# TensorE's order around the first eleven maximum units: one other item behind each unit, fillers behind the first three

**Profile.** How to read it: one execution, slowest core, us unless ns; L and a number is a source line. 1 busy time by engine, 2 the same in 40 slices (tenths; PEclk the granted TensorE clock), 3 DMA queues, 4 the chain that set the end, 5 groups by cost and what they waited for, 6 DMA issues and landing times.

```text
span 280.1 us, 6183 instructions; the slowest of 8 cores (278.3 to 280.1 us)
## 1 busy us (share of the span) xinstructions
PE 250.8 (90%) x2356; PEld 134.7 (48%) x2357; DVE 223.5 (80%) x372; ACT 198.5 (71%) x403; POOL 42.4 (15%) x81
## 2 busy tenths in 40 slices
PE   7848999899999999999888878889999999989975
PEld 3415412222322223233443636776777777768854
DVE  4764979999999999910168889899999999997652
ACT  2552427798998989888655363796887888848983
POOL 3000010110100101190002033303023031130000
PEclk9995959999999999999999999999999999999998
DMA  6365210171452410000005001000011010110000
GB/s 158 96 226 154 79 33 0 29 235 49 133 120 65 137 47 5 20 7 8 0 0 133 23 0 40 2 0 4 2 38 42 0 40 10 30 42 2 0 22 24
DMA packets 12396, 14.37 MB, mean 51 GB/s; under 512 B 2753, under 2 KB 9225, under 8 KB 12361
## 3 DMA queue, kind: packets, MB, share of 16 engines
q1 hardware_dynamic: 11935, 13.71, 17.6%
q10 hardware_dynamic: 432, 0.27, 0.5%
HBM read 8.11 MB, written 2.85 MB: 39 GB/s over the span
## 4 chain that ended last, share of the span: by engine, by line
DVE 40%; PE 36%; ACT 13%; issue 7%; DMA 3%; POOL 0%; SPq 0%; ACTq 0%; DVEq 0%; POOLq 0%
DVE half_max L1517 25%; PE big L728 4%; PE big L715 3%; PE big L924 2%; DVE top L1647 2%; PE big L970 2%; PE big L872 2%; DMA wmod<-in_L_wmod 2%; PE big L672 2%; PE big L901 2%; PE big L681 2%; PE big L951 2%; PE big L1002 1%; ACT probs L1242 1%; PE big L1019 1%
## 5 line engine op out<-in xcount | busy, mean ns | idle before, releaser
L1517 DVE TENSOR_REDUCE half_max<-big 128x2 f32<-128x1024 f32 x80 | 92.2, 1219 | 8.4 <-PE big L672 8.4
L1242 ACT ACTIVATE probs<-big 128x512 f32<-128x512 f32 (+1 forms) x160 | 79.9, 557 | 14.0 <-PE big L715 12.4
L715 PE MATMUL big<-q_stack,k_stack 51*128 51x512 bf16 (+1 forms) x256 | 47.8, 291 | 2.1 <-DMA q_stack<-max_rows 1.5
L672 PE MATMUL big<-k_stack,q_stack 48*128 48x512 bf16 x160 | 42.1, 405 | 3.5 <-DVE half_max L1517 3.5
L728 PE MATMUL big<-probs,v_slots 128*16 128x290 f32 x512 | 43.3, 412 | 0.3 <-ACT probs L1242 0.2
L413 POOL TENSOR_TENSOR turn_sin<-unit,table 128x512 f32<-128x512 f32 x19 | 24.7, 1318 | 99.8 <-DVE unit L1618 99.8
L715 PEld LDWEIGHTS big<-q_stack,k_stack 51*128 51x128 bf16 x256 | 14.3, 94 | 35.7 <-ACT probs L1242 31.0
L872 PE MATMUL big<-wqkv,x_in 128*128 128x512 f32 x40 | 19.2, 602 | 2.5 <-DVE unit L1618 2.2
L728 PEld LDWEIGHTS big<-probs,v_slots 128*16 128x16 f32 x512 | 8.6, 94 | 23.7 <-issue 19.7
L672 PEld LDWEIGHTS big<-k_stack,q_stack 48*128 48x128 bf16 x160 | 9.1, 94 | 11.8 <-DVE half_max L1517 5.8
L970 PE MATMUL big<-heads_t,wout 128*128 128x128 f32 (+1 forms) x80 | 11.2, 283 | 3.2 <-ACT heads_t L1360 3.2
(11 more groups left out here) (184 smaller groups left out, 457.8 us busy)
## 6 DMA issues: line engine op xcount, KB each, us to landing
v_mix<-v_aug SPq DMA_DIRECT2D x20, 130.0 KB, 2.3
wqkv<-in_L_ffn_wqkv SPq DMA_DIRECT2D x2, 768.0 KB
k_stack<-k_rows SPq DMA_DIRECT2D x12, 96.0 KB
k_rows<-parts SPq DMA_DIRECT2D x2, 384.0 KB, 3.3
q_stack<-q_rows SPq DMA_DIRECT2D x12, 60.0 KB
w<-in_L_ffn_w SPq DMA_DIRECT2D x1, 682.0 KB
rope<-in_rope SPq DMA_DIRECT2D x1, 640.0 KB
x_tok<-in_x SPq DMA_DIRECT2D x2, 256.0 KB, 4.7
```

The costliest lines, as they stand in the source:

```text
L672: mm = nc.tensor.matmul(ring[t % 2][:, a, :], q_stack[rows, p, q * P:(q + 1) * P], k_stack[rows, p, half * CH:(half + 1) * CH], start=True ...
L715: mm = nc.tensor.matmul(ps_score[at % BANKS][:, cols], k_stack[rows, p, kt * P:(kt + 1) * P], q_stack[rows, p, own], start=True, stop=True)
L1242: nc.scalar.activation(dst, src, ACT.Exp, scale=ATT_SCALE).then_inc(bank_read, 1)
L1517: nc.vector.tensor_reduce(half_max[:, p % 2, half, :, q], ring[t % 2][:, :, :], AX.X, ALU.max).then_inc(ring_read, 1)
```

**Timings so far.**

- time, median of 3: 283.27 us (282.88 to 283.3)
- the profiled execution's own time: 281.85 us
- its span on the slowest core: 280.1 us
- spans of the 8 cores: 278.3 to 280.1 us
- mean granted clock of the 8 cores: 0.972 to 0.986
- busy of the span: PE 90%, DVE 80%, ACT 71%, POOL 15%
- largest share of the chain that ended last: DVE half_max L1517, 25%

**Task.**

```python
h = _layernorm(x, axis=-1) * (1 + ca) + sa
q = proj(Wq, bq); k = proj(Wk, bk); v = proj(Wv, bv)      # 16 heads of 8
scores = jnp.einsum('bhqd,bhkd->bhqk', q, k) * scale
attn = jax.nn.softmax(scores, axis=-1)
ctx = jnp.einsum('bhqk,bhkd->bhqd', attn, v)
...
x = x + ga * (ctx @ Wo + bo)
h = _layernorm(x, axis=-1) * (1 + cb) + sb
x = x + gb * _L0_ffn_ref(h, ...)        # two layers of local attention and a gated MLP
```

**Modification.** TensorE issues a unit as soon as its ring buffer is free, with one other item behind each: two, five and six fillers behind units 0, 1 and 2; the two picks of the first pair ahead of unit 3 and the first values behind it; the second values behind unit 5, the gate products behind unit 6, and the picks of the second pair behind units 7 to 10. Units 10, 11 and 12 then wait for the copies of these picks, the second pick for VectorE's two reads of the gate products, which move from behind unit 10 to behind unit 6. The banks of the second pair's picks are swapped. Fillers behind the unit stay from unit 11 on (before: from unit 10).

```diff
--- before.py
+++ after.py
@@ -65,7 +65,7 @@
 DRAIN = (1, 1, 1, 1)
 
 FP = 2 * QT
-FIRST_UNITS = 2
+FIRST_WARM = (2, 5, 6)
 TURN_FIRST = 2
 HEAD_START = 4
 LEAD = 6
@@ -619,15 +619,17 @@
             def pick_second(i):
 
                 w, m = SECOND_PICKS[i]
-                pe.wait_ge(v_kept, i % 2 + 1)
+                pe.wait_ge(v_kept, 2)
+                if i == 1:
+                    pe.wait_ge(mod_step, 2)
                 if i >= 2:
                     pe.wait_ge(second_kept, i - 1)
-                pick_rows(1, w, m, bank[6 + i % 2], second_picked)
+                pick_rows(1, w, m, bank[7 - i % 2], second_picked)
 
             def gate_products():
 
                 pe.wait_ge(wmod_loaded, 32)
-                pe.wait_ge(second_kept, 4)
+                pe.wait_ge(v_kept, 1)
                 for s in range(2, 6):
                     nc.tensor.matmul(ps_mod[:, s:s + 1], wmod[:, s * D:(s + 1) * D], silu_c[:, :], start=True, stop=True)
                 nc.tensor.matmul(ps_mod[:, 6:7], wo[:, :], bias4[:, 2:3], start=True, stop=True).then_inc(mod_done, 1)
@@ -668,6 +670,8 @@
                     after(pe, ring_read, t - 1)
                     if k == 0 and p >= BY_PICK:
                         pe.wait_ge(stacked[p], FILL_INC)
+                    elif p and t <= FP + 2:
+                        pe.wait_ge(second_kept, k + 2)
                 rows = head_rows(a, SROWS)
                 mm = nc.tensor.matmul(ring[t % 2][:, a, :], q_stack[rows, p, q * P:(q + 1) * P],
                                       k_stack[rows, p, half * CH:(half + 1) * CH], start=True, stop=True)
@@ -775,32 +779,35 @@
             pe.wait_ge(first_k_kept, 1)
             pe.wait_ge(identity_cast, 1)
             for t in range(FP + HEAD_START):
-                if t == FIRST_UNITS:
-                    pe.wait_ge(h_ready, 2)
+                if t == QT - 2:
                     pick_first(0, 1, q_picked)
                     pick_first(1, 1, k_picked)
-                    pe.wait_ge(rest_ready, 4)
-                    project_values(0)
                 if t == QT - 1:
                     pe.wait_ge(first_q_kept, 2)
                 if t == QT:
                     pe.wait_ge(first_k_kept, 2)
-                    project_values(1)
-                if QT < t <= QT + 4:
-                    pick_second(t - QT - 1)
-                if t == FP:
-                    gate_products()
-                    pe.wait_ge(out_cleared, 1)
                 if t == FP + TURN_FIRST:
                     turn_first()
                 for a in (1, 0):
                     first_pass(t, a)
-                if t >= FP:
+                if t < QT - 2:
+                    pe.wait_ge(h_ready, 2)
+                    keep_warm(FIRST_WARM[t], bank[7])
+                elif t == QT - 2:
+                    pe.wait_ge(rest_ready, 4)
+                    project_values(0)
+                elif t == QT:
+                    project_values(1)
+                elif t == QT + 1:
+                    gate_products()
+                elif QT + 1 < t < QT + 6:
+                    pick_second(t - QT - 2)
+                elif t > FP:
+                    pe.wait_ge(out_cleared, 1)
                     keep_warm(WARM, ps_out)
 
             pe.wait_ge(consts_set, 1)
             pe.wait_ge(v_kept, 2)
-            pe.wait_ge(mod_step, 2)
             pe.wait_ge(spread_loaded, 32)
             for p in range(PAIRS):
                 steps = period_steps(p)
@@ -1206,9 +1213,9 @@
                 stack = (q_stack, k_stack)[w][:, 1, m * CH:m * CH + n]
                 act.wait_ge(second_picked, i + 1)
                 if w:
-                    op = nc.scalar.activation(stack, bank[6 + i % 2][:, 0:n], ACT.Identity, bias=ones_col)
+                    op = nc.scalar.activation(stack, bank[7 - i % 2][:, 0:n], ACT.Identity, bias=ones_col)
                 else:
-                    op = nc.scalar.activation(stack, bank[6 + i % 2][:, 0:n], ACT.Copy)
+                    op = nc.scalar.activation(stack, bank[7 - i % 2][:, 0:n], ACT.Copy)
                 op.then_inc(second_kept, 1)
 
             for i in range(len(SECOND_PICKS)):
@@ -1528,7 +1535,7 @@
                     rests(1)
                 if t == 1:
                     low_parts(1)
-                if t == FP:
+                if t == QT + 1:
                     dve.wait_ge(mod_done, 1)
                     nc.vector.tensor_copy(mod[:, 2:6], ps_mod[:, 2:6]).then_inc(mod_step, 1)
                     nc.vector.tensor_tensor(wo_bv[:, :], ps_mod[:, 6:7], bias4[:, 3:4], ALU.add).then_inc(mod_step, 1)
```

**Outcome.** The kernel now needs 2.3% less time.

The changed kernel takes 276.79 us (median of 4 runs, 276.26 to 278.01) against 283.24 us before: 6.45 us less, a ratio of 0.9773 with a 95% interval of 0.9751 to 0.9796. The profiled execution took 277.01 us, with a span of 275.2 us on its slowest core. Executions in which the cores of one die ran disturbed, 10 to 23 us longer, are not in the ratios; the medians of the last three experiments count one each (without it they are 279.1, 280.3 and 278.2 us).

A forecast was written before the change was run, and what follows sets the result against it. The prediction took VectorE to bound the kernel from its first maximum unit to about 105 us. Its terms, 3.5 - 0.15 + 0.6 = 3.95 us saved, gave 279.3 us, range 277.9 to 281.2.

The forecast's parts named there:

- the opening sets the end: First maximum unit to about 105 us: VectorE's 8.4 us of waits lie before 43 us; opening gains shift all later.
- The term for the order: Waits ahead of units 2, 5 and 6, sum 4.07 us: last unit of first pair ends some 3.5 us earlier.
- The clock's term: Second slow stretch, behind the first maxima: it may stay away, 0 to 1.6 us more gain, taken at 0.6.
- The wait for the turn: Behind the turn of the first maxima: with two reads gone, the wait may grow by 0.1 to 0.2 us.
- The way to the other side: Clock falls during second pair's picks, some 0.6 us over for seven units: 283.9 us; chance of slower 0.05.

The follow-up runs named there:

- the last three experiments: Changed kernel with gate products late, 279.32 us; with the old first half and fillers, 280.41 us; with gate products late and the gap filled, 278.19 us.

**Why the prediction was too timid.**

**That the opening sets the end was right.** It was said that the kernel hangs on VectorE's maximum reductions up to about 105 us, and that whatever the opening wins shifts all that follows. From the second row maxima to the first sum of norms of the local layers it is 99.6 us on every core before and after, and the time fell by 6.45 us, from 283.24 to 276.79.

**The main cause is TensorE's clock.** Before, TensorE was idle from 18 to 20 us and ran at half clock (0.50) from 22 to 28 us and again from 36 to 42 us; most of VectorE's waits behind the first unit lay there. After, the granted clock is 1.00 from 14 to 50 us on all 8 cores. From the first reduction to the second row maxima the median core took 30.90 us before and 25.57 after, 5.33 less. In the old order with only fillers added in TensorE's idle time, two cores kept the clock throughout, and they took 27.18 us: so 30.90 - 27.18 = 3.72 us of the 5.33 are the clock, and 27.18 - 25.57 = 1.61 us the order. With the fillers taken out of the changed kernel, the clock fell on all cores and the time was 281.51 us: 4.7 of the 6.45 us gone. The clock's part is not the fillers' alone: in that kernel without fillers the second slow stretch stayed away, so the order holds part of the clock too.

**The term for the order came out in size by luck, and was wrong in kind.** The prediction took 2.83 + 1.08 + 0.16 = 4.07 us of waits ahead of units 2, 5 and 6 as the cost of the order, less about half a microsecond, so 3.5. On the slowest cores of the two profiled executions that part, from the first reduction to the first row maxima, fell by 17.51 - 13.78 = 3.73 us. But the waits were read at half clock: with fillers alone the first is 2.13 us and the other two are gone. That part then takes 15.38 us, so 2.13 of the 3.73 us are clock as well, and the order's own are 1.60, under half of the 3.5. A reader who had believed the term would have left the fillers out, and got 281.51 us.

**The clock's term was the one that was mis-sized, and it is the step that failed.** The fall behind the first maxima was allowed "between 0 and 1.6 us" and taken at 0.6. On the same two cores the time from the first to the second row maxima fell by 14.18 - 11.80 = 2.38 us. The bound was too low: four waits lay in that slow stretch, of 0.53, 0.28, 0.70 and 0.65 us, 2.16 in all, and the 1.6 left out the first, the one for the turn. They became one of 0.18, which is 1.98 less; about 0.1 us is VectorE's two small reads, which left; the rest is that a reduction behind a wait takes 1.23 us, and one in a run of ten 1.15. The wait for the turn was expected to grow by 0.1 to 0.2 us with the reads gone; it shrank from 0.53 to 0.18, as the turn's five matmuls took 0.45 us at full clock, not 0.71.

**What kept the clock up was not treated as part of the change.** The fillers got one sentence, that they are short beside the gaps. The gate products' move away from the turn got none for the clock. With them put back behind unit 10, and the picks one unit earlier, a second slow stretch came on four of eight cores (1.1 us each), and the kernel took 279.32 us. Filling the idle time ahead of the turn did not cure it: three cores of eight still fell. With the first half of the order as before, fillers behind units 0 and 1 and the products in their early place, five of eight cores fell, four of them behind the products and one ahead of them. So these one-column products are a suspect, and not shown as the cause: whether they, or the idle times of 0.3 to 1.2 us around them, let the clock fall stays open, and so does the exact share of their place. It takes both halves of the change, and the parts don't add up: 2.9 us for fillers alone and 1.5 for all but the fillers, 6.45 for everything.

**One core was read for eight.** The forecast was a difference on one core whose span was 280.1 us. The time is that of the slowest core, and when the clock falls differs by core: before, seven cores had two short slow stretches and one a single stretch from 19 to 32 us, and the slowest core came on average 1.9 us behind the median one (281.5 and 279.6 us over 12 executions). In the changed kernel all cores take the same 25.57 us, and the slowest is 1.0 us behind (275.2 and 274.2 over 4). This narrowing, some 0.9 us, was in no term. By medians the sum is 5.33 + 0.9 = 6.2 of the 6.45 us. By the slowest cores of the two profiled executions it is 3.73 + 2.38 = 6.11 us up to the second row maxima, but their spans differ by 4.9: the changed kernel's slowest core started its first unit 0.5 us later, and lost 0.7 us near 151 to 156 us, where the clock fell once more on it and on one other core, as on no core before. The Trainium skill, page "TensorE: Matmul & The Clock Gate", section "Part 1: The HAM clock gate", says that the window of that activity watch runs freely and isn't reset when a kernel starts. The spread between cores agrees with that: the changed kernel without fillers had 14.97 us from its first reduction to its first row maxima on one core and 19.59 on another.

**The way to the other side is a real mechanism.** It was said that a fall during the picks of the second pair would make each unit with its pick some 0.6 us longer than a reduction. In the changed kernel without fillers that happened on two cores: VectorE waited 0.71 us ahead of each of two units there, and the time was 281.51 us. It is what the fillers prevent; even so it stayed 1.5 us below the kernel before, so the 283.9 us given for it were too many.

The forecast of 279.3 us (277.9 to 281.2) missed by 2.5 us, beyond its range: the right side and the right place, with the clock as a small extra of 0.6 us where it was over half of the gain.

**What to carry to other kernels.**

Before a wait is put down to the order of the work, look at the granted clock of the stretch: a wait of 1.08 us that is gone at full clock isn't the order's. Where the critical engine waits for TensorE behind an idle time of TensorE, price the order at full clock and the clock apart, core by core, and forecast the slowest core, since one core that falls sets the time. A handful of matmuls whose result nobody reads (13 here, in time in which TensorE was idle) can be worth more than the reordering they go with, and reordering can be worth little without them.

**What was not expected of the hardware.**

- The granted clock fell although TensorE was shown as busy: in the kernel with the late gate products and the filled gap, core 6 is shown with matmuls over all of 30 to 32 us (2.00 of 2.00 us busy, from 30.03 to 31.30 by ten one-column matmuls), and was at 0.50 from 32 to 34 us. In the 2 us before these it was shown busy for 1.53.
- A fall can be short or long. In the changed order without fillers it lasted some 3 us on core 3 (0.50 at 22 to 24 us, 1.00 from 26) and some 17 us on cores 0 and 4 (from 18.7 to 35.8).
- The same instructions on eight cores fell on three, four, five or six of them; one trace of one core can show a clean run of a kernel that is not clean.
- The late fall of the changed kernel, near 151 to 156 us on two of eight cores, also came behind one-column matmuls (24 of them, 2.45 us from 148.24 us on core 4). The kernel before has the same 24 matmuls, and no core of it fell there; what makes the difference is open. The fall cost some 0.8 us on the slowest core, which is left to win.
